# A two-layer graph and attention network on one core: values and keys of the first layer stored apart, and one wait of the second layer's step loop taken out

## The chip, the cores and the metric

One core of a Trainium2 chip runs the whole program. The metric is the device time of one execution, in microseconds (us). Before the change it is 5650.28 us, the median of three runs (5648.9 to 5658.04).

## The reference, cut to what matters

Two layers over 6250 nodes with 256 features each, float32. The part of the first layer that the change touches is the attention mix, and behind it two uses of its keys and values:

```python
qkv = (x @ Wqkv.T + bqkv)                  # 6250 x 768, then 8 heads of 32
qn = normalize(q * scale) * (scale * temperature)
kn = normalize(k) * scale                  # keys: normalised by head
vN = concatenate([1, v]) / N               # values: only biased
kv_mod = einsum('bhni,bhnj,bhne->bhije', kn, kn, vN)
kv     = einsum('bhnd,bhne->bhde', kn, vN)
y = A * einsum(qn, qn, kv_mod) + ... + einsum(qn, kv) + ... sum(vN)
```

The values are finished when the bias is added; the keys only when their norms are known. In both layers a graph part runs over 106250 edges sorted by destination. The first layer adds up source rows per node, `segment_sum(x[nbr], dst)`; the second layer weighs the source rows by a softmax over each node's edges and adds them up:

```python
e = alpha_src[row] + alpha_dst[col]
att = exp(e - segment_max(e)) / (sum + 1e-16)
out = segment_sum(att * x_proj[row], col)
```

Feed-forward layers with routed experts, layer norms and a second mix make up the rest; the change does not touch them.

## The kernel before, in words

The nodes lie in 50 tiles of 128 (T = 50). The edges are cut into 880 steps of 128 edges, in 55 turns of 16 steps (U = 16), in halves of 8.

**First layer.** The graph's turns are woven into four stages that each do something else as well: the projections (`qkv0_phase`, 10 turns), two passes over keys and values (`keys0_phase`, 10 turns each), and the queries (25 turns). A graph step runs so: VectorE builds the masks of a half turn (`vector_masks`, lines 297 to 305) and its indices (`vector_rows`, line 323); TensorE makes `pm` (line 377), ScalarE copies it to `mt` (line 339), TensorE makes `pr` from it (line 368), ScalarE copies it to `rows` (line 333), and GpSimd adds these rows to `agg` in DRAM with an indirect transfer (line 355).

`qkv0_phase` takes the tiles in 25 pairs, five pairs to a round, and two graph turns go with a round. Tile u (0 or 1) of pair i has number n = 2i + u. The order of each engine is written out by hand in its `pairs` function:

- TensorE: `products(i, 0)` (line 710, eight matmuls into `pq`), a slot of graph steps, the transposes of the next pair, a slot, `products(i, 1)`, a slot, the transposes of the scaled queries of pair i-1 (line 719), a slot. A slot holds one or two graph steps: 32 steps go over 20 slots, and the slot ahead of `products(i, 1)` holds two steps in the first, third and fourth pair of a round and one step in the second and fifth.
- ScalarE: `roots(i-1)` (line 635), a slot, a copy for the next pair, `squares(i, 0)` (line 628), a slot, `squares(i, 1)`, a slot, `q_out(i-1)` (line 642), a slot. It works in this order, so that graph copies stand behind the squares, which wait for the biased rows.
- VectorE: `scaled(i-1)` (lines 557 to 566), `divided(i-1)` (lines 573 to 587; the last of it writes the scaled queries and keys into `QK`), `biased(i)` (line 547 adds the bias into `QKV`, line 550 adds the fourth product to X), then the masks and indices of graph half turns that fall to this pair.
- SyncE: `sync_pair` loads source rows for the masks (line 287), then `stores(i-1)`: for each tile a wait for `QK`, the keys to DRAM (line 502), the values to DRAM (line 504), and then the queries (line 510).

`QKV` and `QK` have one buffer for each u. So `biased(i)` waits, before it writes over `QKV`, until both stores of the tile two before have landed, by one semaphore for keys and values together:

```python
dve.wait_ge(s_kv[u], landed(i - 1, 2))
```

Keys and values of a node lie side by side in one DRAM array `kv` of 50 x 128 x 512. `keys0_phase` reads halves of them back (line 799), a key part and a value part of 128 columns for each tile.

**Second layer.** `graph1_phase` has the 880 steps alone. GpSimd gathers 128 projected rows for each step (line 2596) into a ring of three turns. ScalarE builds one-hot masks (lines 2807 and 2811). VectorE multiplies the gathered rows by the edge weights (`weigh`, line 2722) into `PR`, four buffers; TensorE multiplies by the one-hot mask into `pa`, four buffers (line 2881, counted by the semaphore `s_pa`); VectorE adds `pa` to the accumulator (`add`, lines 2729 to 2731). In a turn VectorE does `weigh(j)` and then, from j = 2 on, `add(j - 2)`; the last two adds stand at the turn's end. `weigh` of step k waits until the matmul of step k-4 is done, and `add` of step k waits for the matmul of step k. So when `weigh(k)` comes up, `add(k-3)` has been issued behind its wait for the matmul of step k-3.

Of the kernel before, what the change touches and what calls it, by code (L numbers as in the profile page):

```python
# [6 lines left out]
F32 = mybir.dt.float32  # L7
# [7 lines left out]
P = 128  # L15
N = 6250
D = 256
T = 50
# [29 lines left out]
def flat(buf, at, *dims):  # L48

    whole = buf[tuple([slice(None)] * len(buf.shape))]  # L50
    return bass.AP(whole.tensor, whole.offset + at, [list(d) for d in dims])
# [7 lines left out]
def done(n):  # L59

    return n + 3


def landed(i, k=1):

    return 16 * k * (i + 2)
# [7 lines left out]
@contextmanager  # L74
def phase(nc, names, dma_names=()):

    with ExitStack() as held:
        sems = [held.enter_context(nc.semaphore(own(nc, n))) for n in (*names, *dma_names)]
        yield held, sems
        with nc.Block() as block:  # L80
            @block.gpsimd
            def _(pool):
                for s in sems:
                    pool.sem_clear(s)
# [312 lines left out]
FIVE = 5  # L397
# [14 lines left out]
def sync_pair(graph, sp, turn, p, last):  # L412


    if p < 3:
        graph.sync_half(sp, turn + (p + 1) // 2, (p + 1) % 2)
    elif p == FIVE - 1 and not last:
        graph.sync_half(sp, turn + 2, 0)
# [25 lines left out]
def qkv0_phase(nc, g, w, graph):  # L444

    names = ["s_res", "s_xtp", "s_xt", "s_qkvp", "s_qkv", "s_sq", "s_ss",
             "s_sc", "s_nm", "s_fac", "s_fac2", "s_fac3", "s_qk", "s_qtp", "s_qt", "s_bias", "s_cf", "s_root", "s_xs"]
    with phase(nc, names, ["s_w", "s_kv0", "s_kv1", "s_qo0", "s_qo1"]) as (held, sems):
        (s_res, s_xtp, s_xt, s_qkvp, s_qkv, s_sq, s_ss, s_sc, s_nm, s_fac, s_fac2,
         s_fac3, s_qk, s_qtp, s_qt, s_bias, s_cf, s_root, s_xs, s_w, s_kv0, s_kv1, s_qo0, s_qo1) = sems  # L450
        sems.append(g.s_agg)
        s_kv, s_qo = (s_kv0, s_kv1), (s_qo0, s_qo1)

        def sb(name, shape, dt=F32):
            return held.enter_context(nc.sbuf_tensor(own(nc, name), shape, dt))
# [8 lines left out]
        QKV = sb("qkv", [P, 2, 3 * D])  # L464
# [13 lines left out]
        PAIRS0 = T // 2  # L478
# [7 lines left out]
        with nc.Block() as block:  # L486
            @block.sync
            def _(sp):
                for s in (*s_kv, *s_qo):
                    sp.sem_inc(s, 32)  # L490
                sp.dma_start(W[:, :, 0:3 * D], w.L0_mix_Wqkv.rearrange("(c p) o -> p c o", p=P)).then_inc(s_w, 16)
                sp.dma_start(W[:, :, 3 * D:4 * D], w.L0_gnn_W1.rearrange("(c p) o -> p c o", p=P)).then_inc(s_w, 16)
                sp.dma_start(B[:, :], w.L0_mix_bqkv.partition_broadcast(P)).then_inc(s_w, 16)
                for k, b in enumerate((w.L0_gnn_b1, w.L0_gnn_b2, w.L0_mix_bproj)):
                    sp.dma_start(RB[:, k, :], b.partition_broadcast(P)).then_inc(s_w, 16)
                sp.dma_start(C[:, 0:H], w.L0_mix_temperature.partition_broadcast(P)).then_inc(s_w, 16)

                def stores(i):
                    for u in (0, 1):
                        n = i * 2 + u  # L500
                        sp.wait_ge(s_qk, done(n))
                        sp.dma_start(flat(g.kv, n * (P * 2 * D), [2 * D, P], [1, D]),
                                     QK[:, u, D:2 * D]).then_inc(s_kv[u], 16)
                        sp.dma_start(flat(g.kv, n * (P * 2 * D) + D, [2 * D, P], [1, D]),
                                     QKV[:, u, 2 * D:3 * D]).then_inc(s_kv[u], 16)
                    for u in (0, 1):
                        n = i * 2 + u
                        sp.wait_ge(s_qt, done(n))
                        for c in (0, 1):
                            sp.dma_start(flat(g.qT, c * P * NP + n * P, [NP, P], [1, P]),  # L510
                                         QT[:, u, c * P:(c + 1) * P]).then_inc(s_qo[u], 16)

                def pairs(a, first, last):
                    for p in range(FIVE):
                        sync_pair(graph, sp, a * 2, p, last)
                        if not (first and p == 0):
                            stores(a * FIVE + p - 1)

                graph.sync_half(sp, 0, 0)
                rounds(sp, pairs)  # L520
                stores(PAIRS0 - 1)
                for s in (*s_kv, *s_qo):
                    sp.wait_ge(s, landed(PAIRS0 - 1, 2))

            @block.vector
            def _(dve):
# [14 lines left out]
                def biased(i):  # L541
                    for u in (0, 1):
                        n = i * 2 + u
                        dve.wait_ge(s_qkvp, done(n))
                        dve.wait_ge(s_qk, done(n - 2))
                        dve.wait_ge(s_kv[u], landed(i - 1, 2))
                        dve.tensor_tensor(out=QKV[:, u, :], in0=pq[:, u, 0:3 * D], in1=B[:, :],
                                          op=ALU.add).then_inc(s_qkv, 1)
                        dve.wait_ge(s_res, n + 1)
                        dve.tensor_tensor(out=cut(g.X, n * D, [1, D]), in0=pq[:, u, 3 * D:4 * D],  # L550
                                          in1=cut(g.X, n * D, [1, D]), op=ALU.add).then_inc(s_root, 1)
# [17 lines left out]
                def divided(i):  # L569
                    for u in (0, 1):  # L570
                        n = i * 2 + u
                        dve.wait_ge(s_nm, done(n))
                        dve.reciprocal(FA[:, u, :], NM[:, u, :]).then_inc(s_fac2, 1)
                    for u in (0, 1):
                        n = i * 2 + u
                        dve.wait_ge(s_fac2, done(n))
                        dve.tensor_tensor(out=FB[:, u, 0:H], in0=FA[:, u, 0:H], in1=F[:, 0:H], op=ALU.mult)

                        dve.scalar_tensor_tensor(out=FB[:, u, H:2 * H], in0=FA[:, u, H:2 * H],
                                                 scalar=cut(g.valid, n, [1, 1]), in1=F[:, H:2 * H],  # L580
                                                 op0=ALU.mult, op1=ALU.mult).then_inc(s_fac3, 1)
                    for u in (0, 1):
                        n = i * 2 + u
                        dve.wait_ge(s_fac3, done(n))
                        dve.wait_ge(s_qtp, done(n - 2))
                        dve.wait_ge(s_kv[u], landed(i - 1, 2))
                        dve.tensor_tensor(out=QK[:, u, :].rearrange("p (h d) -> p h d", d=HD),
                                          in0=QKV[:, u, 0:2 * D].rearrange("p (h d) -> p h d", d=HD),
                                          in1=cut(FB, u * 2 * H, [1, 2 * H], [0, HD]), op=ALU.mult).then_inc(s_qk, 1)
# [169 lines left out]
def keys0_phase(nc, g, graph, q):  # L759
# [3 lines left out]
    with phase(nc, names, ["s_l0", "s_l1"]) as (held, sems):  # L763
# [22 lines left out]
        with nc.Block() as block:  # L786
            @block.sync
            def _(sp):
                for s in s_l:
                    sp.sem_inc(s, 32)  # L790

                def pairs(a, last):
                    for p in range(FIVE):
                        i = a * FIVE + p
                        sync_pair(graph, sp, first_turn + a * 2, p, last)
                        for u in (0, 1):
                            sp.wait_ge(s_dup, done(i * 2 + u - 2))
                            for c in (0, 1):
                                sp.dma_start(KV[:, u, c, :], flat(g.kv, (i * 2 + u) * (P * 2 * D) + c * D + q * P,
                                                                  [2 * D, P], [1, P])).then_inc(s_l[u], 16)  # L800

                graph.sync_half(sp, first_turn, 0)
                with sp.Fori(0, ROUNDS0 - 1) as a:
                    pairs(a, False)
                pairs(ROUNDS0 - 1, True)
# [1697 lines left out]
def graph1_phase(nc, g):  # L2503
# [7 lines left out]
    with phase(nc, names, ["s_rows", "s_n0", "s_n1", "s_n2"]) as (held, sems):  # L2511
# [53 lines left out]
        def fin(k):  # L2565
            return k + 1 + U
# [4 lines left out]
        with nc.Block() as block:  # L2571
# [34 lines left out]
            def _(dve):  # L2606
# [111 lines left out]

                def weigh(i, b, j):
                    k = i * U + j  # L2720
                    dve.wait_ge(s_pa, fin(k - 4))
                    dve.tensor_tensor(out=PR[:, j % 4, :].rearrange("p (h d) -> p h d", d=HW1),  # L2722
                                      in0=cut(RG, (b * U + j) * XW, [HW1, H], [1, HW1]),
                                      in1=cut(WT, b * P + j, [U, H], [0, HW1]), op=ALU.mult).then_inc(s_pr, 1)
# [209 lines left out]
def gnn_kernel(nc, x, src, dst, w, out):  # L2934
# [2 lines left out]
    g = Bag()  # L2937
    g.esrc = nc.dram_tensor("esrc", [EP], I32)
    g.edst = nc.dram_tensor("edst", [EP], I32)
    g.kv = nc.dram_tensor("kv", [T, P, 2 * D], F32)  # L2940
    g.qT = nc.dram_tensor("qT", [2, P, NP], F32)
    g.srows = nc.dram_tensor("srows", [SROWS, P], F32)
    g.wsteps = nc.dram_tensor("wsteps", [SROWS], I32)
# [98 lines left out]
```

## Time and profile before

| what | value |
|---|---|
| median of three runs | 5650.28 us |
| profiled execution, its own time | 5668.22 us |
| span of the profiled execution | 5666.4 us |
| mean granted TensorE clock | 0.782 |
| PE busy | 3826.8 us, 68% |
| VectorE (DVE) busy | 3381.4 us, 60% |
| GpSimd (POOL) busy | 2784.1 us, 49% |
| ScalarE (ACT) busy | 1714.3 us, 30% |

The profiled execution is 17.9 us above the median. Rows below are in microseconds from the start of its span. PE is the TensorE matmul, SPq the queue of SyncE, DVEq the sequencer of VectorE. A timeline row gives the start, the length, engine, line and operation, the tensors, how many instructions it merges, and in brackets how long the engine was idle before it and what ended that.

### The profile page before, as it was taken

The page shows a single profiled execution, that of the slowest core. Times are in us where ns is not written, and L with a number is a line of the kernel's source. Part 1 is how long each engine was busy: PE and PEld are TensorE (multiplying, and loading weights), DVE is VectorE, ACT ScalarE, POOL GpSimd, SP SyncE. Part 2 cuts the span into 40 slices and gives each one's busy share as a digit, 9 for nine tenths or more (in the row PEclk, how much of TensorE's full clock was granted, in tenths as well). Part 3 has the DMA queues.
Part 4 walks back from the last instruction along what each step waited for, and adds up shares of the span by engine and source line. Part 5 has one row for each costly group of instructions (what it writes and reads, how often), then busy time and mean ns, then how long its engine had stood idle before and what let it go on. Part 6 is the DMA issues. An engine that isn't in the chain of part 4 may idle for free. (4 is left out here: it accounts for less than half of the span.)

```text
span 5666.4 us, 87580 instructions
## 1 busy us (share of the span) xinstructions
PE 3826.8 (68%) x15238; PEld 2359.7 (42%) x15241; DVE 3381.4 (60%) x8773; ACT 1714.3 (30%) x5346; POOL 2784.1 (49%) x2242
## 2 busy tenths in 40 slices
PE   0667677677999996626937884777777775129990
PEld 0333222223777775514624442444444443116660
DVE  4654566667999996632453333777777777214443
ACT  1233344343333232100012321555555552001110
POOL 1655588687888885030030003777777761330006
PEclk9888888788999998655568998766666765569995
DMA  8455577676767677234232113444444430341114
GB/s 282 77 108 107 107 115 109 105 117 98 105 102 105 100 104 165 78 122 130 85 108 75 38 36 92 117 119 114 114 110 114 113 97 0 148 142 62 63 59 138
DMA packets 439410, 592.32 MB, mean 105 GB/s; under 512 B 67429, under 2 KB 375484, under 8 KB 436661
## 3 DMA queue, kind: packets, MB, share of 16 engines
q0 software_dynamic: 184000, 280.60, 28.5%
q1 hardware_dynamic: 225576, 258.61, 15.0%
q10 hardware_dynamic: 29664, 51.54, 2.4%
q14 instruction: 148, 1.20, 0.1%
q8 instruction: 22, 0.36, 0.0%
HBM read 328.75 MB, written 262.60 MB: 104 GB/s over the span
## 5 line engine op out<-in xcount | busy, mean ns | idle before, releaser
L355 POOL DMA_INDIRECT agg<-rows,idx x880 | 1528.8, 1737 | 502.6 <-ACT rows L333 267.2
L2596 POOL DMA_INDIRECT ring<-projected,ix x880 | 872.1, 991 | 879.6 <-ACT ix L2782 581.4
L2881 PE MATMUL pa<-weighted,one_hot 128*128 128x264 f32 x1760 | 785.1, 583 | 328.2 <-DVE weighted L2722 319.8
L368 PE MATMUL pr<-XN,mt 128*128 x1760 | 664.1, 466 | 21.8 <-issue 0.8
L2881 PEld LDWEIGHTS pa<-weighted,one_hot 128*128 128x128 f32 x1760 | 415.8, 270 | 586.1 <-issue 326.9
L1964 POOL DMA_INDIRECT y_in<-expert_out,expert_row x150 | 143.2, 955 | 854.7 <-PEq L1957 806.1
L339 ACT ACTIVATE mt<-pm 128x128 f32<-128x128 f32 x880 | 241.9, 275 | 755.5 <-PE pm L377 744.7
L2722 DVE TENSOR_TENSOR weighted<-ring,step_weight 128x264 f32<-128x264 f32 x880 | 365.7, 421 | 132.6 <-issue 124.4
L2731 DVE TENSOR_TENSOR XN<-pa,XN 128x264 f32 x880 | 376.4, 428 | 105.3 <-PE pa L2881 71.8
L333 ACT ACTIVATE rows<-pr 128x260 f32<-128x260 f32 x880 | 341.1, 388 | 314.0 <-PE pr L368 269.8
L2811 ACT ACTIVATE one_hot<-distance,ones 128x128 f32<-128x128 f32 x880 | 353.4, 402 | 247.3 <-PE pa L2881 227.0
L1095 PE MATMUL py<-z,WS 128*128 128x256 f32 x1700 | 399.6, 379 | 0.0
L368 PEld LDWEIGHTS pr<-XN,mt 128*128 128x128 f32 x1760 | 299.2, 213 | 126.7 <-issue 99.5
L377 PE MATMUL pm<-same_src,one_hot 128*128 128x128 bf16 x880 | 204.6, 233 | 213.5 <-ACT mt L339 157.1
L2807 ACT ACTIVATE distance<-iota,step_rel 128x128 f32<-128x128 f32 x880 | 341.4, 388 | 1.8
L1095 PEld LDWEIGHTS py<-z,WS 128*128 128x128 f32 x1700 | 322.9, 190 | 45.1 <-DVE z L1000 0.3
L1795 ACT ACTIVATE ha<-hb 128x512 f32<-128x512 f32 (+1 forms) x190 | 89.1, 469 | 795.9 <-DVE hb L1830 792.5
L1900 PE MATMUL ph<-XN,xt 128*128 x760 | 280.3, 529 | 30.8 <-issue 26.0
L915 PE MATMUL acc<-z,v 128*32 128x288 f32 (+1 forms) x1600 | 182.1, 536 | 172.4 <-DVE z L862 172.4
L1890 PE MATMUL px<-ident,xi 128*128 128x128 f32 x380 | 76.5, 338 | 302.9 <-DMA xi<-expert_in 302.9
L1922 PE MATMUL py<-w,ht 128*128 (+1 forms) x1028 | 280.5, 426 | 0.8 <-DVE ht L1854 0.8
L377 PEld LDWEIGHTS pm<-same_src,one_hot 128*128 128x128 bf16 x880 | 86.4, 98 | 454.5 <-issue 421.1
(366 smaller groups left out, 6347.3 us busy)
## 6 DMA issues: line engine op xcount, KB each, us to landing
src_rows<-srows SPq DMA_DIRECT2D x110, 512.0 KB, 4.9
agg<-WS ACTq DMA_DIRECT2D x16, 1625.0 KB, 27.4
agg_in<-agg SPq DMA_DIRECT2D x40, 650.0 KB, 7.3
xi<-expert_in SPq DMA_DIRECT2D x190, 128.0 KB, 2.0
expert_out<-yo ACTq DMA_DIRECT2D x190, 128.0 KB, 1.7
expert_in<-zeros SPq DMA_DIRECT2D x47, 512.0 KB, 5.3
agg<-rows,idx POOLq DMA_INDIRECT x880
ring<-projected,ix POOLq DMA_INDIRECT x880
```

The costliest lines, as they stand in the source:

```text
L333: act.activation(self.R[:, j % BATCH, :], self.pr[:, j % 2, 0:GW], ACT.Copy).then_inc(self.s_rc, 1)
L355: pool.indirect_dma_start(out=self.g.agg[a][:, :], out_offset=bass.IndirectOffsetOnAxis(ap=self.IDX[:, h, j:j + 1], axis=0), in_=self.R[:, ...
L368: pe.matmul(self.pr[:, j % 2, 0:GW], self.MT[:, j % 4, :], cut(self.g.XN, at * GW, [1, GW]), start=True, stop=True).then_inc(self.s_r, 1)
L377: pe.matmul(self.pm[:, 0:P], self.OH[:, j // BATCH, j % BATCH, :], self.S[:, j // BATCH, j % BATCH, :], start=True, stop=True).then_inc(se ...
L1095: last = pe.matmul(py[:, q, 0:M], g.WS[:, q, f, :], Z[:, f, :], start=False, stop=f == PAIRS - 1)
L1922: last = pe.matmul(py[:, u, 0:D], HT[:, u, c * P:(c + 1) * P], cut(W2, e * D + c * NE * D, [1, D]), start=c == 0, stop=c == HC - 1)
L2596: pool.indirect_dma_start(out=RG[:, b, j, :], out_offset=None, in_=flat(g.xp, 0, [XW, NP], [1, XW]), in_offset=bass.IndirectOffsetOnAxis(a ...
L2722: dve.tensor_tensor(out=PR[:, j % 4, :].rearrange("p (h d) -> p h d", d=HW1), in0=cut(RG, (b * U + j) * XW, [HW1, H], [1, HW1]), in1=cut(W ...
L2731: dve.tensor_tensor(out=cut(g.XN, at * AW, [1, AW]), in0=pa[:, j % 4, 0:AW], in1=cut(g.XN, at * AW, [1, AW]), op=ALU.add).then_inc(s_acc, 1)
L2807: act.activation(DF[:, j % 4, :], g.iota[:, :], ACT.Abs, bias=cut(g.rel, k, [1, 1]), scale=-1.0).then_inc(s_df, 1)
L2811: act.activation(OH[:, j % 4, :], DF[:, j % 4, :], ACT.Relu, bias=g.ones[:, 0:1], scale=-1.0).then_inc(s_oh, 1)
L2881: pe.matmul(pa[:, j % 4, 0:AW], OH[:, j % 4, :], PR[:, j % 4, :], start=True, stop=True).then_inc(s_pa, 1)
```

## The change

`qkv0_phase` gets a semaphore pair for keys and one for values in place of the common one. The values are stored as soon as they are biased, the keys of the pair before once they are scaled. Each goes to a DRAM array of its own, 50 x 128 x 256, and `keys0_phase` reads from the two. In `graph1_phase` the wait in `weigh` goes.

```diff
-    with phase(nc, names, ["s_w", "s_kv0", "s_kv1", "s_qo0", "s_qo1"]) as (held, sems):
+    with phase(nc, names, ["s_w", "s_ko0", "s_ko1", "s_vo0", "s_vo1", "s_qo0", "s_qo1"]) as (held, sems):
...
-                for s in (*s_kv, *s_qo):
+                for s in (*s_ko, *s_vo):
+                    sp.sem_inc(s, 16)
+                for s in s_qo:
                     sp.sem_inc(s, 32)
...
-                def stores(i):
+                def keys(i):
                     for u in (0, 1):
                         n = i * 2 + u
                         sp.wait_ge(s_qk, done(n))
-                        sp.dma_start(flat(g.kv, n * (P * 2 * D), [2 * D, P], [1, D]),
-                                     QK[:, u, D:2 * D]).then_inc(s_kv[u], 16)
-                        sp.dma_start(flat(g.kv, n * (P * 2 * D) + D, [2 * D, P], [1, D]),
-                                     QKV[:, u, 2 * D:3 * D]).then_inc(s_kv[u], 16)
+                        sp.dma_start(flat(g.kv[0], n * (P * D), [D, P], [1, D]),
+                                     QK[:, u, D:2 * D]).then_inc(s_ko[u], 16)
+
+                def values(i):
+                    for u in (0, 1):
+                        n = i * 2 + u
+                        sp.wait_ge(s_qkv, done(n))
+                        sp.dma_start(flat(g.kv[1], n * (P * D), [D, P], [1, D]),
+                                     QKV[:, u, 2 * D:3 * D]).then_inc(s_vo[u], 16)
+
+                def queries(i):
...
                         sync_pair(graph, sp, a * 2, p, last)
+                        i = a * FIVE + p
                         if not (first and p == 0):
-                            stores(a * FIVE + p - 1)
+                            keys(i - 1)
+                        values(i)
+                        if not (first and p == 0):
+                            queries(i - 1)
...
                         dve.wait_ge(s_qk, done(n - 2))
-                        dve.wait_ge(s_kv[u], landed(i - 1, 2))
+                        dve.wait_ge(s_vo[u], landed(i - 1))
                         dve.tensor_tensor(out=QKV[:, u, :], in0=pq[:, u, 0:3 * D], in1=B[:, :],
...
                         dve.wait_ge(s_qtp, done(n - 2))
-                        dve.wait_ge(s_kv[u], landed(i - 1, 2))
+                        dve.wait_ge(s_ko[u], landed(i - 1))
                         dve.tensor_tensor(out=QK[:, u, :].rearrange("p (h d) -> p h d", d=HD),
...
                             for c in (0, 1):
-                                sp.dma_start(KV[:, u, c, :], flat(g.kv, (i * 2 + u) * (P * 2 * D) + c * D + q * P,
-                                                                  [2 * D, P], [1, P])).then_inc(s_l[u], 16)
+                                sp.dma_start(KV[:, u, c, :], flat(g.kv[c], (i * 2 + u) * (P * D) + q * P,
+                                                                     [D, P], [1, P])).then_inc(s_l[u], 16)
...
                 def weigh(i, b, j):
                     k = i * U + j
-                    dve.wait_ge(s_pa, fin(k - 4))
                     dve.tensor_tensor(out=PR[:, j % 4, :].rearrange("p (h d) -> p h d", d=HW1),
...
-    g.kv = nc.dram_tensor("kv", [T, P, 2 * D], F32)
+    g.kv = [nc.dram_tensor(name, [T, P, D], F32) for name in ("keys0", "values0")]
```

## Rows read from the trace of the kernel before

**Rows 1.** Stretch, us, busy of PE, PEld, DVE, ACT, POOL; granted clock, DMA share, GB/s.

```profile
200.00:650.00 450.00, 320.87 (x994) 163.99 (x992) 228.47 (x550) 163.29 (x504) 245.42 (x151) 0.89 0.60 107
...
660.00:995.00 335.00, 237.43 (x1685) 92.51 (x1684) 228.49 (x390) 143.41 (x520) 270.59 (x156) 0.81 0.72 110
```

**Rows 2.** Waits, 190 to 650 us: who waited for whom, total, times, longest.

```profile
DVE qkv L547 <- PE pq L710: 113.4, 18, 8.2
...
DVE qkv L547 <- DMA kv<-qkv: 84.4, 30, 6.2
```

**Rows 3.** Timeline, 378 to 400 us: the second pair of a round (i = 11).

```profile
385.07 3.60 PE L710 MATMUL pq<-w_qkv,xt 128*128 128x512 f32 x8
...
386.63 0.96 DVE L547 TENSOR_TENSOR qkv<-pq,b_qkv 128x768 f32<-128x768 f32 x1 [1.83 <-DMA kv<-qkv]
...
389.32 0.96 DVE L547 TENSOR_TENSOR qkv<-pq,b_qkv 128x768 f32<-128x768 f32 x1 [1.40 <-DMA kv<-qkv]
...
393.10 3.60 PE L710 MATMUL pq<-w_qkv,xt 128*128 128x512 f32 x8
```

**Rows 4.** Timeline, 400 to 440 us: the third and fourth pair (i = 12, 13).

```profile
404.01 0.96 DVE L547 TENSOR_TENSOR qkv<-pq,b_qkv 128x768 f32<-128x768 f32 x1 [4.11 <-DMA kv<-qkv]
...
405.94 0.27 PE L377 MATMUL pm<-same_src,one_hot 128*128 128x128 bf16 x1 [6.72 <-ACT mt L339]
...
408.15 4.70 PE L710 MATMUL pq<-w_qkv,xt 128*128 128x512 f32 x8
...
416.59 3.60 PE L710 MATMUL pq<-w_qkv,xt 128*128 128x512 f32 x8
...
424.39 0.96 DVE L547 TENSOR_TENSOR qkv<-pq,b_qkv 128x768 f32<-128x768 f32 x1 [1.82 <-DMA kv<-qkv]
...
426.32 0.27 PE L377 MATMUL pm<-same_src,one_hot 128*128 128x128 bf16 x1 [4.35 <-ACT mt L339]
...
427.62 5.20 PE L710 MATMUL pq<-w_qkv,xt 128*128 128x512 f32 x8
```

**Rows 5.** Timeline, 439.5 to 464 us: fifth pair, then the next round's first (i = 14, 15).

```profile
444.50 0.96 DVE L547 TENSOR_TENSOR qkv<-pq,b_qkv 128x768 f32<-128x768 f32 x1 [4.50 <-DMA kv<-qkv]
...
446.53 0.96 DVE L547 TENSOR_TENSOR qkv<-pq,b_qkv 128x768 f32<-128x768 f32 x1 [0.74 <-PE pq L710]
...
452.44 3.67 PE L710 MATMUL pq<-w_qkv,xt 128*128 128x512 f32 x8
...
460.63 0.96 DVE L547 TENSOR_TENSOR qkv<-pq,b_qkv 128x768 f32<-128x768 f32 x1 [3.22 <-DMA kv<-qkv]
...
462.64 0.27 PE L377 MATMUL pm<-same_src,one_hot 128*128 128x128 bf16 x1 [4.98 <-ACT mt L339]
```

**Rows 6.** TensorE alone, 459 to 472 us: the products after that idle time.

```profile
464.00 5.78 PE L710 MATMUL pq<-w_qkv,xt 128*128 128x512 f32 x8
```

**Rows 7.** Groups of GpSimd, 190 to 650 us, and one wait on its queue.

```profile
L355 POOL DMA_INDIRECT agg<-rows,idx x156 | 254.2, 1630 | 206.4 <-ACT rows L333 173.7 <-issue 30.9 <-DMA agg<-rows,idx 1.8
...
DVE idx L323 <- POOLq L354: 4.7, 5, 1.0
```

**Rows 8.** Stores and loads of kv: time to landing, us.

```profile
DMA to landing us min/median/max: 1.7/3.1/6.1
```

**Rows 9.** VectorE's sequencer at line 2721, the wait that goes.

```profile
L2721 DVEq ALU_OP  x144: 40/40/40, 3514.6 to 4671.7; - x144
L2721 DVEq FUSED_REGOPS  x18: 59/73/73, 3514.5 to 4629.6; - x18
```

**Rows 10.** Timeline of VectorE, a turn of the second layer's graph begins.

```profile
4002.20 0.78 DVE L2722 TENSOR_TENSOR weighted<-ring,step_weight 128x264 f32<-128x264 f32 x2 [1.31 <-issue]
...
4003.44 0.43 DVE L2722 TENSOR_TENSOR weighted<-ring,step_weight 128x264 f32<-128x264 f32 x1
4003.79 0.43 DVE L2731 TENSOR_TENSOR XN<-pa,XN 128x264 f32 x1
```

**Rows 11.** Who waited for keys and values read back (line 799).

```profile
ACT k_twice L816: 37.5, 2
```

More of the change, by code:

```diff
@@ L447, in qkv0_phase @@
              "s_sc", "s_nm", "s_fac", "s_fac2", "s_fac3", "s_qk", "s_qtp", "s_qt", "s_bias", "s_cf", "s_root", "s_xs"]
-    with phase(nc, names, ["s_w", "s_kv0", "s_kv1", "s_qo0", "s_qo1"]) as (held, sems):
+    with phase(nc, names, ["s_w", "s_ko0", "s_ko1", "s_vo0", "s_vo1", "s_qo0", "s_qo1"]) as (held, sems):
         (s_res, s_xtp, s_xt, s_qkvp, s_qkv, s_sq, s_ss, s_sc, s_nm, s_fac, s_fac2,
-         s_fac3, s_qk, s_qtp, s_qt, s_bias, s_cf, s_root, s_xs, s_w, s_kv0, s_kv1, s_qo0, s_qo1) = sems
+         s_fac3, s_qk, s_qtp, s_qt, s_bias, s_cf, s_root, s_xs, s_w, s_ko0, s_ko1, s_vo0, s_vo1, s_qo0, s_qo1) = sems
         sems.append(g.s_agg)
-        s_kv, s_qo = (s_kv0, s_kv1), (s_qo0, s_qo1)
+        s_ko, s_vo, s_qo = (s_ko0, s_ko1), (s_vo0, s_vo1), (s_qo0, s_qo1)
         def sb(name, shape, dt=F32):
@@ L515, in pairs @@
                         sync_pair(graph, sp, a * 2, p, last)
+                        i = a * FIVE + p
                         if not (first and p == 0):
-                            stores(a * FIVE + p - 1)
+                            keys(i - 1)
+                        values(i)
+                        if not (first and p == 0):
+                            queries(i - 1)
                 graph.sync_half(sp, 0, 0)
                 rounds(sp, pairs)
-                stores(PAIRS0 - 1)
-                for s in (*s_kv, *s_qo):
+                keys(PAIRS0 - 1)
+                queries(PAIRS0 - 1)
+                for s in (*s_ko, *s_vo):
+                    sp.wait_ge(s, landed(PAIRS0 - 1))
+                for s in s_qo:
                     sp.wait_ge(s, landed(PAIRS0 - 1, 2))
```

## The prediction

> **What bounds the kernel now.** I read the stretches first, then the waits of the stage that the change touches, then its timeline, and at last the second layer's graph. A share of the whole span says little here, since the stages follow each other and each has its own limit. In the projections no engine is full: of 450 us TensorE is busy 320.9, VectorE 228.5, GpSimd 245.4 [rows 1]. So the stage is bound by a chain of waits that goes round the engines. VectorE waits before `biased` (line 547) for two things: 113.4 us for the products and 84.4 us, in 30 waits, for the landing of stores to `kv` [rows 2].
>
> The timeline shows who pays for these waits. `divided(i-1)` writes the scaled keys, SyncE stores them, and `biased(i)` stands right behind and waits until that store has landed: 4.11, 1.82, 4.50 and 3.22 us at u = 0 of four pairs in a row [rows 4, 5]. While VectorE waits, ScalarE stands at `squares(i, 0)`, the graph's copy `mt` stands behind the squares, and TensorE is idle for 6.72, 4.35 and 4.98 us in the first, third and fourth pair of a round [rows 4, 5]. Only then come the products of u = 1, for which VectorE waits again. So in these three pairs the wait lies on the stage's chain. In the second and fifth pair the slot ahead of `products(i, 1)` has one step, TensorE needs nothing of the late squares, and the products go on beside VectorE's wait.
>
> In the second layer's graph VectorE, TensorE and GpSimd hand work round, with 1.31 us without work on VectorE at the start of a turn [rows 10].
>
> **Part 1: the store wait.** The values of pair i are now stored after `biased(i)`, a pair's time ahead of the next `biased`, and pairs come 16 to 20 us apart (from 404.01 to 424.39, from 444.50 to 460.63) [rows 4, 5]. The longest landing is 6.1 us [rows 8]. So this wait goes everywhere. The keys' wait in `divided` has the same cover: it asks for the keys of the pair before, so it costs nothing; were that cover gone, it would cost what it costs now.
>
> What is late next, at each place of a round:
> - Third pair: the products end at 393.10 + 3.60 = 396.70 [rows 3], 7.31 us before 404.01, and the wait is 4.11 [rows 4]. VectorE itself is next, so 4.11 goes in full.
> - Fourth pair: the products end at 420.19, 4.20 before 424.39 [rows 4]. The wait of 1.82 goes in full.
> - First pair: the products end at 456.11, 4.52 before 460.63 [rows 5]. The wait of 3.22 goes in full.
> - Second pair: the waits are 1.83 and 1.40, but the second products end at 388.67 and `biased` begins at 389.32 [rows 3]. What goes from the chain is 0.65.
> - Fifth pair: the wait of 4.50 goes, but `biased` at u = 1 waited 0.74 for products [rows 5] that TensorE made without that wait's help. I take 0.15.
>
> A round saves 4.11 + 1.82 + 3.22 + 0.65 + 0.15 = 9.95 us. Five rounds save 49.8; the very first pair has no store before it, less 3.2: **46.6 us** of the 84.4.
>
> **Part 2: TensorE's clock.** After the idle times of 6.72, 4.35 and 4.98 us the eight products take 4.70, 5.20 and 5.78 us; where TensorE has been busy they take 3.60 [rows 3 to 6]. That is 1.1, 1.6 and 2.2 us, on the chain, and the two to four short matmuls ahead of them are slow too (I add 0.6 each, an estimate by the same ratio). So the slow level, 1.2 instead of 2.4 GHz, costs 1.7 + 2.2 + 2.8 = 6.7 us a round. Without the store wait the idle times become 6.72 - 4.11 = 2.61, 4.35 - 1.82 = 2.53 and 4.98 - 3.22 = 1.76 us. Nothing in these rows shows a gap of such a size. The ends are 0 (all stay slow) and 5 x 6.7 less the first pair = 31 us. The shortest, 1.76, is far below the shortest that was seen slow (4.35), and I give it back: 4 x 2.8 = 11. For the two others I take half, 5 x 3.9 / 2 = 10. Sum **21 us**.
>
> The Trainium skill ("TensorE: Matmul & The Clock Gate", HAM oscillation) says that waits between groups of matmuls let the clock gate close, so that every group starts slow, and that work without long idle gaps keeps it open. By it all three gaps would lose their slow start, and this part would be 31 and not 21. The trace agrees so far that each of the three long gaps is followed by slow products.
>
> **Part 3: friction.** GpSimd issues 156 scatters with 254.2 us busy and 206.4 idle, and VectorE's indices already wait 4.7 us in 5 waits for GpSimd's queue [rows 7]. Five rounds of 32 scatters at 1.63 + 0.3 (estimate of the spacing from the 30.9 us of issue) are 309 us; the stage shrinks to some 390. So GpSimd doesn't bound it on average, but the idle it had while ScalarE stood still is what shrinks, and backlogs come up. Ends: 0, and 4.7 us for each of the five rounds, 24. I take 1 us a round, **5 us** lost, nearer to what the row shows.
>
> **Part 4: what moves on SyncE's queue.** The number and size of the stores stay. `values(i)` stands ahead of `queries(i-1)`, and behind it also the next `sync_pair`. Its wait is over when `biased(i, 1)` is done. The query store waits for ScalarE's `q_out`, behind `squares(i, 1)`, which needs that same `biased`. So the values' wait is always the earlier one. The two values stores take a few tenths each to issue, while SyncE would wait anyhow: nothing. The last pair's keys and queries are stored as before: nothing at the stage's end.
>
> **Part 5: reading back.** The loads of line 799 keep their number and their 512 bytes a row; the pitch halves. Their landing shows as a wait only at the two passes' starts, 37.5 us in 2 waits [rows 11], which is mostly the change of stage. No row prices the new pitch. I take nothing; the keys passes last about 335 us for 25 pairs [rows 1], 13.4 us a pair, and a landing of 6.1 us at most [rows 8] is covered.
>
> **Part 6: the step product.** The wait that goes is always met: `add(k-3)` has waited for a later matmul. It rides on the product itself. What costs time is the sequencer's arithmetic for its value, 144 x 40 ns and 18 x 73 ns, 7.1 us in all, three a turn [rows 9]. In the running turn nothing shows: `add` starts 0.35 us after `weigh` although it has waits of its own (4003.44, 4003.79) [rows 10]. At the turn's start VectorE's 1.31 us of idle is sequencer work, and one of the three instructions ends it; with its hand-over I put it at twice its 40 ns. Ends 0 and 2 x 7.1 = 14; I take 54 x 0.08 = **4 us**.
>
> **Sum.** 46.6 + 21 - 5 + 4 = 67 us. The profiled execution took 5668.2 us (span 5666.4 and 1.8 around it), so it would become 5601. That execution is 17.9 us above the median of the runs; the same 67 us from 5650.3 give **5583 us**, 1.2% less. A measurement of this kernel can tell about 0.2%, 11 us, from no change.
>
> **The rivals.**
> - *The clock comes back whole.* Then part 2 is 31, and with friction at its low end the saving is 46.6 + 31 + 4 = 82: 5568. For it: gaps of 2.6 us are closer to 1.76 than to 6.72. Chance 0.27.
> - *The clock stays slow, or GpSimd takes the place.* With part 2 at 0 and friction at 5, 46; with friction at 24 too, 27: 5604 to 5623. For it: the keys pass, whose TensorE is about as busy (237 of 335 us), was granted only 0.81 [rows 1]. Against: the products here are longer matmuls. Chance 0.22.
> - *The wait was covered.* If something I don't see, such as ScalarE's order, takes up the wait, only part 6 is left: 5646. The rows speak against it, since TensorE's idle time ends right behind `biased`. Chance 0.02.
> - *Slower: the keys passes wait for their loads.* With two arrays the rows read back could land late in `keys0_phase`. The cover is about 13.4 us a pair; from there on each pair of the 50 pays. It decides against the change once it passes 67 / 50 = 1.3 us a pair; with 2.7 us a pair it is 135, and the time 5718. Against: landings of at most 6.1 us, loads of the same size. Chance 0.02.
>
> **How the numbers follow.** The forecast has 0.47. Its own ends, a few us of friction and clock to either side, are 5573 to 5595. With the rival on its faster side down to 5568 less the second half of part 6's bound, and that on its slower side up to the middle of 5604 to 5623, the range is 5562 to 5612. Faster by over 0.2% hold the forecast and the first two rivals: 0.96. Same 0.02, slower 0.02.
>
> **What would show it.** In the new profile `biased` should have no wait for `kv` worth naming in place of 84.4 us; pairs should follow 2 to 7 us closer in the first, third and fourth place, and TensorE's idle times there should be about 1.8 and 2.6 us. The eight products behind them tell part 2: 3.6 us if the clock holds. GpSimd's queue as a releaser of the indices tells part 3. The two keys passes should last what they do now. In the second layer the idle time before `weigh` should fall by a few us. I am wrong if VectorE waits as long for something else before line 547, if products are as slow behind shorter gaps, or if the second layer moves by more than its 14 us.

## The result and the profile after

The changed kernel takes 5568.1 us, the median of four runs (5561.4 to 5585.3), against 5654.2 us for the kernel before in runs beside it. The ratio is 0.9847, 95% interval 0.9833 to 0.9862. The forecast was 5583 us, with a range of 5562 to 5612, and a saving of 67 us; 86 were measured. The profiled execution took 5571.2 us, span 5569.4, 97.0 less than the one before.

Measured from a function's first instruction to its last in the two traces, the 97 us come from these places:

| stage | before | after | saving | forecast |
|---|---|---|---|---|
| projections, `qkv0_phase` | 524.0 | 456.0 | 68.0 | 46.6 + 21 - 5 = 62.6 |
| two keys passes | 708.1 | 707.5 | 0.6 | 0 |
| queries | 850.6 | 848.3 | 2.3 | 0 |
| means, `mean0_phase` | 118.8 | 110.8 | 8.0 | 0 |
| second layer's graph, `graph1_phase` | 1221.5 | 1198.2 | 23.3 | 4 |
| all else | | | -5.2 | 0 |

The stretches of the projections, which answer to [rows 1], and of the second layer's graph in the changed kernel (us, busy of PE, PEld, DVE, ACT, POOL, granted clock, DMA share, GB/s):

```profile
190.00:585.00 395.00, 308.12 (x1020) 159.08 (x1019) 232.64 (x556) 167.65 (x518) 253.52 (x156) 0.95 0.71 124
...
3409.00:4607.00 1198.00, 809.60 (x2200) 454.56 (x2200) 896.95 (x2991) 683.24 (x2036) 867.66 (x880) 0.74 0.42 112
```

The projections' granted clock rose from 0.89 to 0.95. The same two stretches of the kernel before:

```profile
190.00:650.00 460.00, 329.36 (x1019) 168.30 (x1017) 235.44 (x558) 167.59 (x517) 252.80 (x156) 0.89 0.60 107
...
3484.00:4705.00 1221.00, 852.97 (x2200) 493.11 (x2200) 902.91 (x2991) 682.51 (x2036) 872.14 (x880) 0.68 0.40 110
```

In the projections all engines do the same work in 65 us less; VectorE's 235 and GpSimd's 253 us of busy time stay. In the second graph TensorE's busy time falls by 43 us for the same 2200 matmuls, with the clock up from 0.68 to 0.74: this is the view that the prediction had no term for.

The waits of the projections answer to [rows 2] and [rows 7]; line 563 is line 547 of before, 726 is 710:

```profile
DVE qkv L563 <- PE pq L726: 130.8, 29, 8.2
POOL agg L355 <- ACT rows L333: 101.8, 51, 6.0
...
DVE idx L323 <- POOLq L354: 4.7, 5, 1.0
```

No wait of `biased` for a store is left of the 84.4 us. The wait for products grew by 17.4 us, from 113.4: in the second and fifth pair `biased` at u = 0 now begins early, and the one at u = 1 then waits 2.86 and 4.6 us for the second products, while the other pairs wait less than they did. GpSimd's 173.7 us of idle behind `rows` fell to 101.8, and yet the indices wait for its queue exactly as long as before, 4.7 us.

One round's end in the timeline, changed kernel, 370 to 404 us: the third, fourth and fifth pair.

```profile
370.23 0.95 DVE L563 TENSOR_TENSOR qkv<-pq,b_qkv 128x768 f32<-128x768 f32 x1
...
372.15 0.22 PE L377 MATMUL pm<-same_src,one_hot 128*128 128x128 bf16 x1 [2.53 <-ACT mt L339]
373.45 3.60 PE L726 MATMUL pq<-w_qkv,xt 128*128 128x512 f32 x8
377.24 0.96 DVE L563 TENSOR_TENSOR qkv<-pq,b_qkv 128x768 f32<-128x768 f32 x1 [5.73 <-PE pq L726]
...
386.70 0.95 DVE L563 TENSOR_TENSOR qkv<-pq,b_qkv 128x768 f32<-128x768 f32 x1
...
388.62 0.27 PE L377 MATMUL pm<-same_src,one_hot 128*128 128x128 bf16 x1 [2.44 <-ACT mt L339]
389.91 6.02 PE L726 MATMUL pq<-w_qkv,xt 128*128 128x512 f32 x8
396.13 0.96 DVE L563 TENSOR_TENSOR qkv<-pq,b_qkv 128x768 f32<-128x768 f32 x1 [8.16 <-PE pq L726]
```

Read against [rows 4]: `biased` at u = 0 has no idle time before it. Behind a gap of 2.53 us the eight products take 3.60 us, so `biased` at u = 1 follows 7.01 us after u = 0. In the kernel before it began at 413.04 in the third pair and at 433.01 in the fourth, 9.03 and 8.62 us after u = 0:

```profile
413.04 0.96 DVE L547 TENSOR_TENSOR qkv<-pq,b_qkv 128x768 f32<-128x768 f32 x1 [7.74 <-PE pq L710]
...
433.01 0.96 DVE L547 TENSOR_TENSOR qkv<-pq,b_qkv 128x768 f32<-128x768 f32 x1 [7.33 <-PE pq L710]
```

Behind a gap of 2.44 us in the changed kernel's fourth pair the products take 6.02, longer than in any place of [rows 4]. Nearly the same gap can go either way. Over the stage, the products of u = 1 are slow in 8 of 25 pairs of the changed kernel (4.57 to 6.02 us), in 15 of the kernel before.

### The profile page after: what moved, and what is told of

Its sections match the earlier page's. It is cut to its first block and busy times, and to the rows that moved or that the text cites. A ratio compares the mean times of both kernels' runs of the same rounds, so it can differ in the third digit from the quotient of the medians.

```text
span 5569.4 us, 87325 instructions
## 1 busy us (share of the span) xinstructions
PE 3752.8 (67%) x15240; PEld 2307.9 (41%) x15241; DVE 3374.6 (61%) x8773; ACT 1714.6 (31%) x5346; POOL 2772.4 (50%) x2242
## 5 line engine op out<-in xcount | busy, mean ns | idle before, releaser
L2896 PE MATMUL pa<-weighted,one_hot 128*128 128x264 f32 x1760 | 747.5, 550 | 345.1 <-DVE weighted L2737 333.3
L2896 PEld LDWEIGHTS pa<-weighted,one_hot 128*128 128x128 f32 x1760 | 382.3, 252 | 609.9 <-issue 312.3
L1854 DVE COPY xt<-px 128x256 f32<-128x256 f32 x190 | 73.3, 418 | 305.4 <-PE px L1906 303.9
```

Source lines behind the costliest of these rows:

```text
L2896: pe.matmul(pa[:, j % 4, 0:AW], OH[:, j % 4, :], PR[:, j % 4, :], start=True, stop=True).then_inc(s_pa, 1)
```

## The experiments

Each runs beside the kernel before on its chip; ratios are to that one. Stage lengths are of the profiled execution.

**The first part alone.**

```diff
 def weigh(i, b, j):        # in the changed kernel
     k = i * U + j
+    dve.wait_ge(s_pa, fin(k - 4))
```

> The change without its second-layer part: values stored once biased, keys once scaled, two arrays, and the wait in weigh kept. Theory 1: the projections give 68 us (524.0 to 456.0 us in the two traces) and nothing else of the first part gives or costs anything, so the time is about 5654 - 68 = 5586. Rival: part of the 82 us that the two medians are apart comes from the clock elsewhere or from the arrays' new places in DRAM; then the projections still give 68 in the trace but the total is more than 10 us away from 5586.

5596.0 us, ratio 0.9869 (0.9852 to 0.9886), 74 us less than the median beside it. Applied to the 5654 us of the expectation, the ratio gives 5580, within 10 us of its 5586. Projections 455.2 us as in the changed kernel, second graph 1221.6 as in the kernel before; the means, whose code is the same in both, take 118.8 as before. The first part gives some 68 us in the projections and little elsewhere: the two spans are 70.5 us apart.

**The second part alone.**

```diff
 def weigh(i, b, j):        # in the kernel before
     k = i * U + j
-    dve.wait_ge(s_pa, fin(k - 4))
```

> The kernel before with only the wait in weigh taken out. Theory 1 (the prediction's): 4 us, at most 14, from the sequencer's arithmetic for the wait's value at the start of a turn. Theory 2: 23 us, as graph1_phase shrank from 1221.5 to 1198.2 us between the two traces, because the turn's start lies on the chain that goes round VectorE, TensorE and GpSimd and TensorE's clock rises with it. Theory 3: 0 to 5 us, and the 23 us are a matter of how TensorE's clock happened to fall in the two profiled executions.

5632.5 us, ratio 0.9950 (0.9932 to 0.9969): 18 to 39 us less. The six runs lie between 5631.9 and 5657.0, two of them above 5648, and those of the kernel before beside them between 5656.4 and 5680.1, so one execution shows more of the gain than another. Second graph 1193.6 us. The prediction's 4 us and its bound of 14 are refuted. Both parts together by the two ratios are 0.982; the changed kernel, below, measured 0.9834 (0.9820 to 0.9848), so they add up within the intervals.

**The wait kept, its arithmetic gone.**

```diff
-    dve.wait_ge(s_pa, fin(k - 4))
+    dve.wait_ge(s_pa, U)
```

> The kernel before with the wait in weigh kept, but on the constant 16, which is met from the start: the semaphore is still asked on every product, the arithmetic for its value is gone. If the arithmetic was what cost (prediction, theory 2), this is as fast as wait_only. If the asking itself cost, it is as slow as before.

5640.9 us, ratio 0.9958 (0.9942 to 0.9973); second graph 1193.9 us. Within the intervals as fast as without the wait, so the stage's gain comes when the register instructions for the wait's value go, and asking the semaphore costs nothing that shows in the time. The start of a turn tells more. With the constant, VectorE's idle time there stays at 1.30 us (median of 53 turns; 1.31 before, 1.23 without the wait), since the wait now stands as an instruction of its own, of 21 ns, twice a turn. What goes as without the wait is an idle time of 0.12 us ahead of the third product, which falls to 0.03. From the end of a turn's last add to the third product of the next it is 2.56 us before, 2.45 here and 2.39 in wait_only. This is such a start with the constant:

```profile
4010.02 0.78 DVE L2722 TENSOR_TENSOR weighted<-ring,step_weight 128x264 f32<-128x264 f32 x2 [1.28 <-issue]
```

**Biased waits for the keys' store too.**

```diff
 dve.wait_ge(s_vo[u], landed(i - 1))      # in biased, first part alone
+dve.wait_ge(s_ko[u], landed(i - 1))
```

> As split_only, but biased waits also for the keys of the pair before to have landed, as in the kernel before. If the wait behind the fresh keys' store was the whole cost (theory 1), the gain of split_only goes but for 1 or 2 us, since one store in place of two has to land: waits of about 3 us at u = 0, total about 5654 - 15 = 5640. If the early issue of the values was what helped (less to land at once), half or more of the 68 us stays: under 5620.

5641.6 us, ratio 0.9955 (0.9938 to 0.9972), where the first part alone has 0.9869. Projections 510.0 us: 54.8 of the 68.8 us are back with one wait. The other 14 are more than the 1 or 2 us expected. They are the size of what the landings take less: `biased` at u = 0 waits 66.1 us in all for the keys' store, where the kernel before has 79.9 for the two stores. The profiled execution's second graph took 1201.2 us with the very code of that stage that took 1221.6 in split_only, a first sign that this stage has more than one pace; the runs lie between 5627 and 5653 us.

**TensorE kept busy in the projections.**

```diff
+if p in (0, 2, 3):          # in the kernel before, TensorE
+    pe.wait_ge(s_qkv, done(i * 2 - 1))
+    pe.wait_ge(s_root, done(i * 2 - 1))
+    for _ in range(32):
+        pe.matmul(pq[:, 1, 0:P], g.lower_b[:, :], g.iota_b[:, :], start=True, stop=True)
 slot(turn, 4 * p + 1)
 products(i, 1)
```

> The kernel before with 32 small bf16 matmuls (128 columns, results never read) on TensorE ahead of the graph slot in the first, third and fourth pair of a round, where TensorE stands idle for 4.2 to 6.7 us. The store wait stays. If the slow products behind these gaps are a price of their own on the chain (prediction, part 2: 6.7 us a round, 31 us in all), the eight products there take 3.6 us in place of 4.7 to 6.0 and the time falls by up to 31 us, less what the fillers overrun. If the clock is no term of the sum, the time stays or rises.

5647.8 us, ratio 0.9990 (0.9980 to 0.9999); projections 515.5 us, 8.5 less. Part of that is scatter, as the unfilled stage took 521.5 to 527.5 us in the traces with its old code. The fillers were over too early: gaps of 2.1 to 5.1 us were left in the 14 places behind the first pair, and only three got fast products, behind 2.8 to 3.5 us. Where one did, in the fourth pair, the chain shows the clock's price by itself. TensorE alone in this run:

```profile
424.10 0.22 PE L377 MATMUL pm<-same_src,one_hot 128*128 128x128 bf16 x1 [2.83 <-ACT mt L339]
...
424.91 3.60 PE L710 MATMUL pq<-w_qkv,xt 128*128 128x512 f32 x8
```

and VectorE in it:

```profile
422.17 0.96 DVE L547 TENSOR_TENSOR qkv<-pq,b_qkv 128x768 f32<-128x768 f32 x1 [1.83 <-DMA kv<-qkv]
...
428.70 0.96 DVE L547 TENSOR_TENSOR qkv<-pq,b_qkv 128x768 f32<-128x768 f32 x1 [5.24 <-PE pq L710]
```

The store wait is the same 1.83 us, and the two `biased` are 6.53 us apart; in the kernel before the same pair has 433.01 - 424.39 = 8.62, with 5.20 us of products [rows 4]. So 2.1 us, against the prediction's 2.2 for this place.

**TensorE kept busy at the start of a turn.**

```diff
 if j == 12:                 # in the kernel before, second graph, TensorE
     to_edges(i + 1)
     factors(i + 1)
+if j == U - 1:
+    for _ in range(16):
+        pe.matmul(st[:, P:2 * P], g.lower_b[:, :], g.iota_b[:, :], start=True, stop=True)
```

> The kernel before with 16 such matmuls on TensorE at the end of each turn of the second layer's graph, where it idles for about 3.1 us; the wait in weigh stays. If the 28 us that wait_only gives come mainly through TensorE's clock, this gives as much or more without touching the wait: rounds of three turns at a granted clock above 0.75 and 61 to 63 us in place of 64.8 at 0.68. If they come from VectorE's shorter start of a turn alone, this gives nothing or costs a few us, since the fillers delay the first step when they overrun.

5624.6 us, ratio 0.9952 (0.9938 to 0.9966); second graph 1191.9 us with `weigh`'s wait in place. Work that nobody reads gives what the removed wait gives. The second graph's stretch in this run, in the kernel without the wait, and in the one with the constant, in this order:

```profile
3468.00:4660.00 1192.00, 828.80 (x3064) 492.77 (x3064) 896.44 (x2991) 683.24 (x2036) 870.19 (x880) 0.78 0.41 113
```

```profile
3475.00:4669.00 1194.00, 814.00 (x2200) 459.00 (x2200) 899.02 (x2991) 684.03 (x2036) 869.60 (x880) 0.73 0.42 113
```

```profile
3479.00:4673.00 1194.00, 795.58 (x2200) 443.55 (x2200) 895.86 (x2991) 683.29 (x2036) 867.75 (x880) 0.75 0.42 112
```

VectorE and GpSimd do the same work in all of them as in the kernel before. TensorE's clock is 0.73 to 0.78, not 0.68. In the filled kernel VectorE's start of a turn is as long as before (1.32 us of idle, 2.56 to the third product), so the gain can't come from there. What changed is TensorE's clock, and its idle time ahead of a turn's first matmul into `pa`, with a median of 2.25 us in place of 3.14.

**The suspected cost doubled.**

```diff
+if j < 3:                   # in the kernel before
+    dve.wait_ge(s_pa, fin(k - 8))
 dve.wait_ge(s_pa, fin(k - 4))
```

> The kernel before with one more always met wait ahead of the first three products of a turn, which brings three more register instructions a turn: twice the suspected cost. If VectorE's start of a turn carries the cost, graph1_phase grows by about 0.1 to 0.2 us a turn, 5 to 10 us, or by up to 28. If any shift of the start breaks a locked pattern of slow clock, it gets faster by 10 to 28 us like wait_only.

5656.9 us, ratio 1.0005 (0.9996 to 1.0014); second graph 1223.5 us at a granted clock of 0.70:

```profile
3475.00:4699.00 1224.00, 829.30 (x2200) 474.17 (x2200) 898.26 (x2991) 682.44 (x2036) 868.20 (x880) 0.70 0.40 110
```

The sequencer's view has 162 more instructions of 40 ns on the new line, three a turn. The start of a turn is longer for it, 1.40 us of idle and 2.74 to the third product, 0.18 us a turn or 10 us in 53 turns. The stage takes 2 us more in the trace and the runs tell nothing apart. But TensorE's busy time fell here too, from 853 to 829 us, so this run by itself can hide a direct price behind a gain of clock.

Rounds of equal clock part the two. A round is three turns, and I take the 16 whole ones between the first and the last. At a granted clock of 0.68 a round takes 64.9 us on average before, 64.6 in wait_only and 65.2 in start_doubled; at 0.77 it takes 63.2 us with the wait (biased_waits_keys) and 63.2 without (wait_only). These are few rounds, 2 to 14 of a kind. By them I estimate that the wait itself changes a round by 0.3 us at most, 5 us in the 18 rounds, while the step from 0.68 to 0.77 changes it by 1.7 us within biased_waits_keys alone.

**The arrays alone.**

```diff
-g.kv = nc.dram_tensor("kv", [T, P, 2 * D], F32)
+g.kv = [nc.dram_tensor(name, [T, P, D], F32) for name in ("keys0", "values0")]
```

with stores and loads addressed to them in the old order.

> The kernel before with its old order of stores, but keys and values in two arrays. The prediction priced the arrays at nothing: within 0.3% of before, the two keys passes within 2 us of 708. Rival: the halved pitch of the rows read back costs or gives in keys0_phase, more than 5 us.

5653.4 us, ratio 1.0002 (0.9993 to 1.0011); the keys passes take 706.5 us. The arrays cost and give nothing that shows.

**The changed kernel again, and with fillers.** The last two add to the changed kernel the 16 matmuls at the turns' ends, and then 12 in the projections' gaps besides.

> The changed kernel, unchanged, on the chip of the next two, to compare them with: ratio 0.985 as before, if split_only (0.9869) and wait_only (0.995) simply add up: 0.982; if the clock's share is shared between them, nearer 0.986.

5568.7 us, ratio 0.9834 (0.9820 to 0.9848). Projections 455.9, second graph 1199.6 us.

> The changed kernel with 16 small matmuls on TensorE at the end of each turn of the second layer's graph. If filled_turn_start and the removed wait work by the same thing, TensorE's clock, the two together give little more than one: graph1_phase 1180 to 1198 us, total within 10 us of after_again. If they are two things, both gains add up: graph1_phase about 1165, total 25 us less. GpSimd's gathers, some 62 us a round, are the floor.

5549.9 us, ratio 0.9809 (0.9795 to 0.9822). Second graph 1173.7 us:

```profile
3407.00:4581.00 1174.00, 815.10 (x3064) 477.94 (x3064) 894.37 (x2991) 686.99 (x2036) 869.87 (x880) 0.81 0.43 114
```

Between the two cases of the expectation: 26 us in the trace, 19 in the medians. Wait and fillers together take 47.8 us off the 1221.5 of the kernel before, where each alone takes 28 to 30. The removed wait had not used up what the clock can give; it went from 0.73 in after_again to 0.81. The floor that the expectation names, 62 us a round, is none: rounds of 60.3 us stand in this trace.

> As after_turns_filled, and 12 such matmuls in the projections' gaps of 1.8 to 2.6 us. In the changed kernel 7 of the 14 gaps are still followed by slow products, 1 to 2.4 us each. If the clock is what is left there, the projections go from 456 to about 443 us. If the fillers overrun the short gaps, they cost up to 1 us at each of the 14.

5544.1 us, ratio 0.9798 (0.9785 to 0.9811), the lowest median here, though its interval and that of the run above overlap. Projections 450.0 us, where the two traces without these fillers have 453.8 and 455.9, so 4 to 6 us and not 13; second graph 1174.4. From the pair i = 13 on all products take 3.6 us; before it there are still slow ones. In the changed kernel it was six of the 14 gaps, in both traces, that slow products followed, not seven.

## Why the prediction was right, and where it was not

**Part 1, the store wait: right.** The clean test is a round of the changed kernel without any slow product: from the first pair of its fourth round to the first of its fifth, 420.45 to 499.54, are 79.1 us. The same stretch before is 460.63 to 558.32, 97.7 us. The 18.6 us compare with 9.95 for the wait and 6.7 for the clock. The idle time before `biased` at u = 0 is gone in all five places, and in the second and fifth pair the second products took over as the bound. Place by place in this round, wait and clock together: 6.0 us in the third pair (5.8 by the prediction's prices), 4.0 in the fourth (4.0), 0.3 in the second (0.65), but 1.4 in the fifth, where the prediction took 0.15 with no row for it, and 6.9 in the first (6.0), where the wait was 4.11 here and not the 3.22 of its row. These two make the 2 us that 18.6 is above the sum of 16.65. `divided` waits for no store, as argued. biased_waits_keys shows the cause, as one wait put back undoes 54.8 us.

**Part 2, the clock: right in size, half by luck.** The places lost 2.0, 2.1 and 2.7 us between the two `biased` where the clock held (7.0 for 9.03 in the third pair, 6.53 for 8.62 in the fourth, from filled_projections, and 427.11 - 420.45 = 6.66 for 9.34 in the first), against 1.7, 2.2 and 2.8. The gaps themselves came as forecast: 1.6 to 1.9 us in the first pair, 2.5 to 2.6 in the third, 2.4 in the fourth, against 1.76, 2.61 and 2.53. Of the 14 gaps, 8 lost their slow products: three of four in the first pair, four of five in the third, one of five in the fourth. Over the 14 places the distance between the two `biased` shrank by 19.4 us, against the 21; the very first pair lost 1.6. The midpoint that I took for the open gaps, about 2.5 us, hides that the third pair nearly always recovered and the fourth nearly never, and the reason for giving back the first pair whole, that its gap is far below the shortest seen slow, fails once: of its four gaps the shortest, 1.58 us, is the one with slow products behind it (5.29 us). By the Trainium skill ("TensorE: Matmul & The Clock Gate", HAM oscillation) I had put the case that all would recover at 31 us; gaps of 2.4 us followed by 6.02 us of products speak against it.

**Part 3, friction: too high.** 5 us were taken, and the indices' wait for GpSimd stayed at 4.7 us in all. So of the 68.0 us some 18 are the clock's, for 21, and 50 are left for 46.6 - 5: the wait was worth more than priced and the friction did not come. Errors of both signs brought the sum near, 68.0 against 62.6.

**Parts 4 and 5: right.** Nothing waits for SyncE's new order. Reading back shows 38.4 us in 2 waits after, 37.5 before [rows 11], and two_arrays is level with before.

**Part 6, the step product: the term that failed.** The prediction put 4 us, at most 14, "one of the three instructions ends it; with its hand-over I put it at twice its 40 ns". The 0.08 us a turn are right for the first product: the start of a turn is idle for 1.31 us before [rows 10] and 1.23 after, as this row of the changed kernel shows:

```profile
3919.56 0.78 DVE L2737 TENSOR_TENSOR weighted<-ring,step_weight 128x264 f32<-128x264 f32 x2 [1.23 <-issue]
```

The third product, 0.09 us sooner, was left out, so VectorE's way is shorter by 0.17 us a turn, 9 us if all of it counted, and rounds of equal clock show at most some 5. That is inside the bound of 14. The step that failed is the bound itself, 2 x 7.1, which took the sequencer's arithmetic for all that the wait could cost; the stage gave 23.3 us in the trace, and the prediction's own sign of being wrong, a second layer that moves by more than 14 us, came true. What I left out is that TensorE idles through that start (3.08 us at 4002.76 in the kernel before) and that its granted clock in this stage was 0.68. With the wait's arithmetic in place, rounds of three turns repeat at 64.8 us with a granted clock of 0.68 through all the kernel before; without it, the two traces of the changed kernel have rounds of 61 to 64 us at 0.74 to 0.86 between those of 0.66 to 0.71. It is the same effect as in part 2, which I had costed for the projections and never asked for in the second layer. The support: rounds of equal clock take the same time with the wait and without, two ways to take the arithmetic out gave 0.5% and 0.4%, fillers that leave it in gave 0.5%, and doubling it gave none. What stays open is why a start that is 0.10 us (constant_wait) or 0.17 us (wait_only) shorter tips it. Of six programs with the old wait and no filler at the turns' start, five profiled executions show 1218 to 1224 us and one, biased_waits_keys, 1201; all four without the arithmetic show 1194 to 1200. So the slow pattern is not bound to the wait, only more frequent with it, and no run here fixes the point of tipping.

**The means.** `mean0_phase` is 118.8 us in the trace of before and 110.8 in that of after, with no edit in it. Its 300 matmuls take 74.7 us of TensorE at a clock of 0.79 in split_only, where it is 118.8 long too, and 67.0 at 0.87 after:

```profile
2141.70:2260.50 118.80, 74.71 (x300) 56.39 (x300) 76.50 (x60) 17.55 (x50) 0.00 (x0) 0.79 0.71 226
```

```profile
2148.10:2258.90 110.80, 66.97 (x300) 51.20 (x300) 76.47 (x60) 17.23 (x50) 0.00 (x0) 0.87 0.76 243
```

In the other traces it takes 111 to 113 or 119 us, with no pattern by program that I can see. So 8 of the 97 us between the two profiled executions are not the change's.

**The rivals and the range.** The covered wait and the slower keys passes are refuted by split_only and two_arrays. The time landed where the first rival put it, 5568, but not by its mechanism: only 8 of 14 gaps recovered, and the rest of the way came from the second layer. That the time lies inside the range is in part luck: without the 19 us that the second layer gave beyond its term, it would lie near the forecast, and the range had room for 7 of them, the second half of part 6's bound. By the rule given for it the range would be 5561 to 5614, 1 us lower and 2 us higher than the 5562 and 5612 on record.

## What to carry to other kernels

A store of fresh data right ahead of a write to its neighbour in the same buffer set is a wait of a whole landing: give each store its own semaphore, issue it when its own data is ready, and the wait has a pair's time to vanish in. When a wait is taken off a loop that passes through TensorE, cost it twice: once for itself, and once for the slow matmuls behind TensorE's gap, and ask the same of every stage that the change touches, also where it only saves tenths of a microsecond. Where TensorE idles for some three microseconds in each turn of a stage at a low granted clock, a few matmuls that nobody reads are worth trying: in the second layer's graph they gave 0.5% to the kernel before and 0.3% to the changed one. In the projections they gave 0.1%.

## What the runs showed of the hardware that I had not expected

A wait that is always met cost VectorE time in two places of a turn, and by two causes. Ahead of the first product 0.07 of the 0.08 us stayed when the value was a constant (1.30 us of idle, 1.31 with the arithmetic, 1.23 without the wait); ahead of the third product 0.09 us went with the arithmetic alone (0.12 to 0.03 us). TensorE's level behind a gap is not a matter of the gap alone: 2.53 us was followed by products of 3.60, 2.44 us by 6.02, 16 us apart in one trace, and in the kernel before, after 6.72 us, they took 4.70. And a stage can repeat a slow pattern for a whole millisecond (64.8 us rounds at 0.68) that the same code of that stage leaves in another program's execution.
